# Even frames' odd features stacked as high and low halves, in an audio tower kernel

**Profile.** One profiled execution on the slowest core, in us unless ns is written; L12 is line 12 of the kernel. 1 busy time (PEld: TensorE's weight loads), 2 busy tenths in 40 slices (PEclk: granted clock), 3 DMA queues, 4 the chain that ended last, 5 costly groups with the idle time before them and its releaser, 6 DMA issues.

```text
span 202.6 us, 4063 instructions
## 1 busy us (share of the span) xinstructions
PE 193.7 (96%) x1354; PEld 159.4 (79%) x1354; DVE 130.4 (64%) x462; ACT 119.9 (59%) x216; POOL 42.8 (21%) x63
## 2 busy tenths in 40 slices
PE   7899999998899999999799999999999999999991
PEld 3899999994369969879669879789689699756651
DVE  1454444437636487999996787796836624569893
ACT  3454433335776676797299295493591798279430
POOL 2000000001412356274542622340100200020000
PEclk9999999999999999999999999999999999999999
DMA  5563530000000520708335034003005000004336
GB/s 149 124 150 70 121 70 7 0 0 2 2 3 0 115 40 3 144 14 81 78 78 81 0 78 79 0 0 78 2 16 65 0 2 3 0 0 151 127 124 206
DMA packets 34216, 11.46 MB, mean 57 GB/s; under 512 B 27128, under 2 KB 34136, under 8 KB 34200
## 3 DMA queue, kind: packets, MB, share of 16 engines
q1 hardware_dynamic: 33510, 10.61, 25.2%
q10 hardware_dynamic: 690, 0.65, 1.0%
HBM read 3.48 MB, written 3.06 MB: 32 GB/s over the span
## 4 chain that ended last, share of the span: by engine, by line
PE 71%; DVE 13%; POOL 4%; issue 4%; ACT 3%; DMA 3%; SPq 1%; DVEq 1%; POOLq 0%; ACTq 0%
PE bank L588 20%; PE bank L456 17%; PE bank L572 5%; PE bank L571 5%; PE bank L573 5%; PE bank L620 4%; PE bank L409 3%; PE bank L607 2%; DVE z L1059 2%; PE bank L608 2%; POOL h_halves L371 2%; DMA ht_halves<-h_halves 1%; DMA zt<-z_split 1%; POOL ln_rstd L397 1%; PE bank L426 1%
## 5 line engine op out<-in xcount | busy, mean ns | idle before, releaser
L588 PE MATMUL bank<-z,e 128*128 128x129 f32 (+1 forms) x576 | 68.1, 276 | 0.0
L588 PEld LDWEIGHTS bank<-z,e 128*128 128x128 f32 (+1 forms) x576 | 66.7, 190 | 0.9
L795 ACT ACTIVATE e<-bank,shift_c 128x746 f32<-128x746 f32 x48 | 42.4, 882 | 29.1 <-PE bank L573 26.8
L571 PE MATMUL bank<-zt 128*128 128x373 f16 x94 | 30.3, 322 | 1.3 <-DMA zt<-z_split 1.3
L572 PE MATMUL bank<-zt 128*128 128x373 f16 x96 | 30.9, 322 | 0.1
L573 PE MATMUL bank<-zt 128*128 128x373 f16 x96 | 30.9, 322 | 0.0
L847 ACT ACTIVATE g<-bank,fc_bias 128x374 f32<-128x374 f32 x32 | 15.7, 574 | 10.9 <-PE bank L608 10.9
L745 ACT ACTIVATE y<-bank,bias_c 128x373 f32 (+1 forms) x16 | 9.1, 572 | 20.1 <-PE bank L456 20.1
L391 POOL TENSOR_TENSOR ln_rstd<-ln_var,minus_half 128x6 f32<-128x6 f32 x8 | 10.9, 1358 | 43.8 <-DVE ln_mean L1022 43.8
L923 DVE BATCH_NORM_STATS2 bn<-y (+1 forms) x16 | 8.8, 548 | 17.1 <-ACT y L745 17.1
L810 ACT ACTIVATE n<-h,ln_off,ln_rstd 128x128 f32<-128x128 f32 x48 | 19.2, 482 | 0.0
(11 more groups left out here) (144 smaller groups left out, 308.7 us busy)
## 6 DMA issues: line engine op xcount, KB each, us to landing
out<-r SPq DMA_DIRECT2D x7, 256.0 KB
xin<-in_x SPq DMA_DIRECT2D x8, 160.0 KB
out<-r SPq DMA_DIRECT2D x7, 117.0 KB
xin<-in_x SPq DMA_DIRECT2D x8, 74.4 KB
xin<-in_x SPq DMA_DIRECT2D x16, 32.0 KB
fc_rows<-in_L_ffn_fc_w SPq DMA_DIRECT2D x1, 256.0 KB, 3.2
out<-r ACTq DMA_DIRECT2D x1, 256.0 KB
xin<-in_x SPq DMA_DIRECT2D x8, 29.2 KB
```

Source lines behind the costliest of these rows:

```text
L571: nc.tensor.matmul(dst, w_hi_z, zt[:, par, 0, 0:NP], start=True, stop=False)
L588: last = nc.tensor.matmul(o_ps[:, par, j * (C + 1):(j + 1) * (C + 1)], e[0:rows, k, tile_cols(i):tile_cols(i) + P], z[zu][0:rows, k, :], s ...
L795: nc.scalar.activation(e[:, i, 0:T].rearrange("p (a n) -> p a n", a=2), s_bufs[i % 3 if b >= 2 else i % 2], ACT.Exp, bias=shift_c[:, :]).t ...
```

**Old kernel.**

| what | value |
|---|---|
| median of three runs | 204.66 us (204.17 to 205.22) |
| the profiled execution, its own time | 204.47 us |
| its span in the trace | 202.6 us |
| TensorE busy | 193.7 us, 96% |
| VectorE, ScalarE, GpSimd busy | 130.4, 119.9, 42.8 us |
| products of the first layer, line 456 | 192 of them |
| granted TensorE clock | 1.0 |

**Reference program.**

```python
g = x[:, idx, :].reshape(B, 746, 400)         # x: 8 x 750 x 80, five frames in a window
y = relu(einsum('blk,ok->blo', g, W) + b)      # W: 128 x 400
h = (y - mean(y, (0, 1))) * rsqrt(var(y, (0, 1)) + 1e-5) * gamma + beta
n = layernorm(h)
h = h + softmax(n @ n.T) @ n                   # attention within each batch element
n = layernorm(h)
h = h + haar_ffn(n)                            # Haar transform, interpolation, two linear layers with gelu
```

**Change tried.** For even parity the 64 rows of odd features that matter are stacked twice in `xb_both`, the high half above the low half, and `w_both` holds their high weights twice. One product of 128 rows takes the place of two (96 rows, high weights with high and with low features). The low weights still meet all 96 rows of `xb_hi`, and odd parity is as before: 11 + 12 products for a frame. ScalarE makes one more copy for a frame and VectorE one more subtraction; ScalarE makes two copies of weights at the start. The hand-over of the first frame in two parts (`xa0_tr`, `xa0_hi_ok`) now holds for all frames. The second frame is transposed before the first frame's products with low weights, not after them.

```diff
@@ -38,6 +38,7 @@
 XW = P + SPAN * PB
 WPAD = D + P + SPAN * PF
 X_DMAS = 5
+HB = 2 * PB
 
 KC = HID // P
 CH = C // 2
@@ -80,6 +81,7 @@
 
         w_hi = sb("w_hi", [P, 2, SPAN + 1, C], F32R)
         w_lo = sb("w_lo", [P, 2, SPAN + 1, C], F32R)
+        w_both = sb("w_both", [P, C], F32R)
         fc1_t = sb("fc1_t", [C, HID])
         fc1_hi = sb("fc1_hi", [P, HID], F32R)
         fc1_lo = sb("fc1_lo", [P, HID], F32R)
@@ -90,6 +92,7 @@
         xa_lo = [sb(f"xa_lo{u}", [P, NPX + 1], F32R) for u in range(2)]
         xb_hi = [sb(f"xb_hi{u}", [SPAN * PB, NPE], F32R) for u in range(2)]
         xb_lo = [sb(f"xb_lo{u}", [SPAN * PB, NPE], F32R) for u in range(2)]
+        xb_both = [sb(f"xb_both{u}", [P, NPE], F32R) for u in range(2)]
         y = sb("y", [C, (B - 1) * T + TPAD])
         bn = sb("bn", [C, 2 * B + 1, 6])
         bn_part = sb("bn_part", [C, 2])
@@ -183,9 +186,10 @@
         wb_ok = sem("wb_ok")
         wt_tr = sem("wt_tr")
         w_hi_ok, w_lo_ok = sem("w_hi_ok"), sem("w_lo_ok")
+        w_both_ok = sem("w_both_ok")
         x_tr = sem("x_tr")
         x_hi_ok, x_lo_ok = sem("x_hi_ok"), sem("x_lo_ok")
-        xa0_tr, xa0_hi_ok = sem("xa0_tr"), sem("xa0_hi_ok")
+        xa_tr, xa_hi_ok = sem("xa_tr"), sem("xa_hi_ok")
         y_mm = sem("y_mm")
         y_ok = sem("y_ok")
         y_st = sem("y_st")
@@ -334,6 +338,7 @@
                 pool.memset(xa_lo[u][:, NPX:NPX + 1].bitcast(FP32), 0.0)
                 pool.memset(xb_hi[u][:, NP:NPE].bitcast(FP32), 0.0)
                 pool.memset(xb_lo[u][:, NP:NPE].bitcast(FP32), 0.0)
+                pool.memset(xb_both[u][:, NP:NPE].bitcast(FP32), 0.0)
             pool.memset(y[:, B * T:], 0.0)
             pool.memset(zt[:, :, :, NPE:], 0.0)
             pool.memset(e[:, :, T:], 1.0)
@@ -425,8 +430,7 @@
                 for j in range(NB):
                     last = nc.tensor.transpose(xa_ps[:, P * j:P * j + XROWS[j]], xin[u][0:XROWS[j], j, 0:P],
                                                ident[0:XROWS[j], 0:XROWS[j]])
-                if isinstance(b, int) and b == 0:
-                    last.then_inc(xa0_tr, 1)
+                last.then_inc(xa_tr, 1)
                 for j in range(NB):
                     last = nc.tensor.transpose(xb_ps[:, P * j:P * j + ROWS[j]], xin[u][0:ROWS[j], j, P:XW],
                                                ident[0:ROWS[j], 0:ROWS[j]])
@@ -438,29 +442,36 @@
                 for par in range(2):
                     if not (isinstance(b, int) and b == 0):
                         pe.wait_ge(y_ok, 2 * b - 1 + par)
-                    k = 0
+                    k, count = 0, 3 * (SPAN + 1) - (par == 0)
                     for w, (xa, xb), ready in ((w_hi, (xa_hi, xb_hi), x_hi_ok), (w_hi, (xa_lo, xb_lo), x_lo_ok),
                                                (w_lo, (xa_hi, xb_hi), None)):
                         first = isinstance(b, int) and b == 0 and par == 0 and k == 0
                         if par == 0 and ready is not None and not first:
                             pe.wait_ge(ready, b + 1)
+                        if par == 0 and ready is None and isinstance(b, int) and b == 0:
+                            pe.wait_ge(x_hi_ok, 1)
                         if ready is None and isinstance(b, int) and b == 0:
                             pe.wait_ge(w_lo_ok, par + 1)
                         for s in range(SPAN + 1):
                             if s < SPAN:
                                 lhs, rhs = w[:, par, s, :], xa[u][:, s:s + NPE]
+                            elif par == 0 and xa is xa_lo:
+                                lhs, rhs = w_both[:, :], xb_both[u][:, :]
+                                if isinstance(b, int) and b == 0:
+                                    pe.wait_ge(w_both_ok, 2)
+                            elif par == 0 and w is w_hi:
+                                continue
                             else:
-                                if first:
-                                    pe.wait_ge(x_hi_ok, 1)
                                 lhs, rhs = w[0:SPAN * PB, par, s, :], xb[u][:, :]
                             last = nc.tensor.matmul(y_ps[:, par, 0:NPE], lhs, rhs,
-                                                    start=(k == 0), stop=(k == 3 * (SPAN + 1) - 1))
+                                                    start=(k == 0), stop=(k == count - 1))
                             k += 1
                         if first:
                             transpose_w(1)
+                        elif par == 0 and w is w_hi and isinstance(b, int) and b == 0:
+                            transpose_x(1, 1, 0)
                     last.then_inc(y_mm, 1)
                     if par == 0 and isinstance(b, int) and b == 0:
-                        transpose_x(1, 1, 0)
                         pe.wait_ge(w_hi_ok, 2)
 
             pe.wait_ge(warm_ok, 1)
@@ -471,7 +482,7 @@
             transpose_w(0)
             transpose_x(0, 0, 0)
             pe.wait_ge(w_hi_ok, 1)
-            pe.wait_ge(xa0_hi_ok, 1)
+            pe.wait_ge(xa_hi_ok, 1)
             pe.wait_ge(cleared, 4)
             context_products(0, 0)
             with pe.Fori(0, B // 2 - 1) as i:
@@ -729,14 +740,15 @@
 
             def frames_hi(b, u):
                 if isinstance(b, int) and b == 0:
-                    act.wait_ge(xa0_tr, 1)
-                    nc.scalar.activation(xa_hi[u][:, 0:NPX], xa_ps, ACT.Copy).then_inc(xa0_hi_ok, 1)
-                    act.wait_ge(x_tr, 1)
+                    act.wait_ge(xa_tr, 1)
+                    nc.scalar.activation(xa_hi[u][:, 0:NPX], xa_ps, ACT.Copy).then_inc(xa_hi_ok, 1)
                 else:
-                    act.wait_ge(x_tr, b + 1)
+                    act.wait_ge(xa_tr, b + 1)
                     if not (isinstance(b, int) and b == 1):
                         act.wait_ge(y_mm, 2 * b - 2)
-                    nc.scalar.activation(xa_hi[u][:, 0:NPX], xa_ps, ACT.Copy)
+                    nc.scalar.activation(xa_hi[u][:, 0:NPX], xa_ps, ACT.Copy).then_inc(xa_hi_ok, 1)
+                act.wait_ge(x_tr, b + 1)
+                nc.scalar.activation(xb_both[u][0:HB, 0:NP], xb_ps[0:HB, :], ACT.Copy)
                 nc.scalar.activation(xb_hi[u][:, 0:NP], xb_ps, ACT.Copy).then_inc(x_hi_ok, 1)
 
             def relu(b):
@@ -747,6 +759,10 @@
 
             weights_hi(0)
             frames_hi(0, 0)
+            act.wait_ge(w_hi_ok, 1)
+            for at in (0, HB):
+                nc.scalar.activation(w_both[at:at + HB, :], w_hi[0:HB, 0, SPAN, :].bitcast(FP32), ACT.Copy)\
+                  .then_inc(w_both_ok, 1)
             weights_hi(1)
             frames_hi(1, 1)
             act.wait_ge(bias_in, 16)
@@ -907,13 +923,11 @@
                     wb[:, par, :, :], wpad[:, at:at + SPAN * PF].rearrange("p (s n) -> p s n", n=PF)[:, :, 0:PB])
             last.then_inc(wb_ok, 1)
             def frames_lo(b, u):
-                if isinstance(b, int) and b == 0:
-                    dve.wait_ge(xa0_hi_ok, 1)
-                else:
-                    dve.wait_ge(x_hi_ok, b + 1)
+                dve.wait_ge(xa_hi_ok, b + 1)
                 nc.vector.tensor_tensor(xa_lo[u][:, 0:NPX], xa_ps, xa_hi[u][:, 0:NPX].bitcast(FP32), ALU.subtract)
-                if isinstance(b, int) and b == 0:
-                    dve.wait_ge(x_hi_ok, 1)
+                dve.wait_ge(x_hi_ok, b + 1)
+                nc.vector.tensor_tensor(xb_both[u][HB:P, 0:NP], xb_ps[0:HB, :],
+                                        xb_hi[u][0:HB, 0:NP].bitcast(FP32), ALU.subtract)
                 nc.vector.tensor_tensor(xb_lo[u][:, 0:NP], xb_ps, xb_hi[u][:, 0:NP].bitcast(FP32), ALU.subtract)\
                   .then_inc(x_lo_ok, 1)
 
```

**After the run.** New time over old: 0.9958, so close to no change.

The median went from 205.01 to 203.91 us over 22 runs each, the runs of before having been taken again beside those of after. The two medians lie 1.10 us apart; the ratio of the two kernels' times, by which the gain is judged here, is 0.9958, with a 95% interval of 0.9947 to 0.9968, that is 0.86 us less (1.09 to 0.66). One run of before took 399.79 us, counts as slow and is not in the ratio. The profiled execution took 203.70 us with a span of 201.9 us, against 202.6 us before.

A forecast was written before the change was run, and what follows sets the result against it. TensorE was taken to bound the kernel while the frames are multiplied (12.00 to 45.20 us). The terms -1.20 + 0.55 - 0.20 = -0.85 us gave 203.8 us, range 203.2 to 204.7.

The forecast's parts named there:

- The product taken out is the gain: While TensorE multiplies the frames: one product of 24 per frame removed, on the path in seven frames, 7 x 0.172 = 1.20 us less.
- The first frame is late: First frame: one more ScalarE copy and VectorE subtraction start the low products near 8.25 us, 0.55 us late.
- The wait ahead of the third frame's transposes: Near 11.94 us: the 0.20 us wait should go, since the second frame's transposes come earlier among the products.
- Handing the frames over in parts shortens nothing that TensorE waits for: Over the frames' products: no gain from the hand-over; extra copy and subtraction (like ones 0.49 and 0.53 us) hidden behind products.
- The chain behind the last products shifts whole: Behind the last products: the ScalarE, VectorE and GpSimd chain, starting with the last product's eviction, shifts whole; no size of its own.
- The way to slower that the forecast named: Longer hole near 7.6 us lowers TensorE's granted clock for two frames, or later stages realign badly: about 206 us, chance 0.06.

**Why the prediction was right, and where its steps were not.**

The forecast was 203.8 us (a gain of 0.85 on the 204.66 us of the first three runs); measured were 203.91 us and a gain of 0.86 (0.66 to 1.09). The main step held, but three terms were missized or missing, and they cancelled: that the two gains agree to 0.01 us is luck.

**The product taken out is the gain: right.** The forecast took 0.172 us for one product of 24 in seven frames, 1.20 us in all, since TensorE was busy without a gap over these frames. The traces show 1.29 us less from the third frame's transposes to the end of the products, with 4.62 us on average from frame to frame instead of 4.81. This is the main cause: with one product for each frame put back into the changed kernel, the time rose to 205.25 us, a ratio of 1.0018 to the kernel before where the change has 0.9958, so eight products are worth 0.0060 x 205 = 1.23 us (about 0.9 to 1.6 by the two intervals), no less than the whole gain. A product of 128 rows took 334 ns like one of 96 rows (333), so stacking costs TensorE nothing.

**The first frame is late: right in kind, 0.14 us too small.** The forecast had the low products 0.55 us late, behind one more copy on ScalarE and one more subtraction on VectorE; the trace has 0.69. The term that was too small is that of VectorE's two subtractions. ScalarE's copy ended as forecast (7.34, which is 7.20 with the later start of 0.14 us taken off). From its end to the end of the second subtraction the forecast allowed 1.0 us (7.2 to 8.2), though its own two times of 0.53 add up to 1.06; the trace has 1.13 (7.34 to 8.47), since the two ran one after the other, 0.56 us apart (7.37 and 7.93) and each of 0.54. In the kernel before, two subtractions had started 0.47 us apart though each took 0.53 or more (6.50 and 6.97); nothing of that overlap was left here. The Trainium skill, page "VectorE: DVE Perf Modes", section "Two Vector instructions with no wait between them", states as a model that an instruction starts only when every earlier one has finished if its output starts in another group of 32 partitions than the last one's. The new subtraction writes from partition 64 and its neighbours from 0, and the trace agrees: the later one started 0.02 us after the end of the earlier (7.37 + 0.54 = 7.91). With the first frame left at 12 products the third frame's transposes started 5.30 us after the first product instead of 6.03, and the kernel took 203.68 us in six runs, ratio 0.9934 (0.9910 to 0.9958): about 0.5 us less than the change, though the two intervals touch.

**The wait ahead of the third frame's transposes: gone, but worth a fifth to a half of the 0.20 us forecast.** The 0.20 us were the idle time of the weight loader, and the product before it was still running in that time. The transposes started 0.22 us after the last product had started (11.73 to 11.95), against 0.18 where there is no wait (12.56 to 12.74): 0.04 us of it were TensorE's, and with the slower start of the frame behind it 0.1 us at most (4.85 us for that frame, 4.80 on average for the four behind it). To read such a wait, the matmul's own starts are to be taken and not the loader's idle time.

**"Handing the frames over in parts shortens nothing that TensorE waits for": wrong at the start.** It holds in the steady frames: with the stacked product and the old hand-over a frame took the same 4.61 us. But that kernel took 205.12 us, ratio 1.0013 (1.0000 to 1.0027), because TensorE waited 0.92 us for VectorE's subtractions of the second frame, which began only after ScalarE's third copy. The forecast counted the extra copy and subtraction of the second frame as hidden; they are hidden only since the frame is transposed earlier and handed over in parts; the runs do not part these two. Without them the gain would not have been there. By themselves they gave part of it: with all 12 products, but the new order and hand-over, the kernel took 0.3 to 0.5 us less than before (ratios 0.9987, 0.9968 to 1.0007, and 0.9976, 0.9960 to 0.9992, in two sets of runs). In its trace 0.16 us of that lies ahead of the second layer and 0.33 behind, in the part told next.

**"The chain behind the last products shifts whole": wrong by 0.2 us.** The part behind the first layer became 0.19 us shorter, 54.84 us instead of 55.03, and not through anything the change computes. The two new tiles move the later ones up in SBUF, and GpSimd's wait for a transpose by DMA went from 3.54 to 3.26 us. The kernel before with nothing but these tiles added waited 3.29 us; the whole change with the tiles allocated last waited 3.51 us. From issue to landing these transposes took 2.8 us (median of ten) with the old place and 2.5 or 2.6 with the new. What this is worth in the total is not settled: the ratios were 0.9989 (0.9975 to 1.0003) and 0.9965 (0.9951 to 0.9979), which allow nothing as well as 0.3 us. Why the transpose lands sooner stays open.

Added up, with the later start of 0.14 us taken off: to the third frame's transposes the traces show +0.65 us where the forecast had 0.55 - 0.20 = +0.35, over the steady frames -1.29 instead of -1.20, behind the first layer -0.19 instead of 0; the sum is -0.83 where the forecast had -0.85. The way to slower that the forecast named, a lower granted clock after the longer hole in the first frame, did not come: in the profiled execution the granted clock stayed at 1.00, its upper level, in every stretch, and the products behind the hole ran as before (three in 0.78 us after it, 0.76 before). Over the 22 runs of the change the mean granted clock of the span was 0.994 to 1.000, and over later runs of the kernel before as well. In the one trace here with a mean of 0.996 (12 products, new hand-over) it reads 1.00 until TensorE has done its last product and 0.50, the lower level, at the end.

**What to carry to other kernels.**

Where a matmul has unused rows, stacking a second small operand under the first removes a whole product at no cost to TensorE (here 0.17 us a frame while TensorE was busy throughout). Count the copies that feed the stack in the first tiles, where no slack has built up yet, and try the old form there (0.7 us less to the third frame's transposes here, and about 0.5 us of the total, which six runs do not settle). When a new tile is added, compare the later stages too, since a gain of some tenths may come from where tiles lie; allocating the new tiles last, or the tiles alone, told it apart here in the traces, not in the total times.

**What the runs showed that was not expected.**

A transpose by DMA landed about 0.25 us sooner or later by the place of tiles in SBUF: 3.26 to 3.29 us of waiting, and 2.5 or 2.6 us from issue to landing, in seven traces with the two new tiles allocated ahead of the later ones, which so lie some 3.5 KB of each partition higher; 3.51 to 3.54 and 2.8 us in three with the old place. Four kernels with the moved tiles (one product put back, the stack alone, the hand-over alone, the first frame as before) lasted a further 0.15 us less behind the first layer (54.64 to 54.70 us against 54.80 and 54.84); no run here explains that.

The executions of one kernel differ by over 1 us (204.04 to 205.45 for that of before), and part of that lies in the first 8 us. Two executions of the same kernel, the 12-product one with the new hand-over; the slower of them (205.36 us):

```profile
5.01 0.85 PE L420 MATMUL bank<-ident,wpad 128*128 128x128 f32 x3
...
5.87 0.83 PE L431 MATMUL bank<-ident,xin 128*128 128x128 f32 x3
```

and the faster (204.07 us):

```profile
4.89 0.49 PE L420 MATMUL bank<-ident,wpad 128*128 128x128 f32 x3
...
5.33 0.49 PE L431 MATMUL bank<-ident,xin 128*128 128x128 f32 x3
```

The same transposes take 0.85 and 0.49 us, though the granted clock of that stretch is given as 1.00, the upper level, in both. By the first products the slower execution is 0.67 us behind (7.32 against 6.65), nearly as much as the whole change moves. At the second layer's first transpose it is 1.29 us behind (46.13 against 44.84). Most of the rest comes at the fifth frame, whose transposes start 5.31 us after the fourth frame's (4.80 in the faster one), with a wait for its input:

```profile
22.79 0.54 PE L431 MATMUL bank<-ident,xin 128*128 128x128 f32 x3 [0.33 <-DMA xin<-in_x]
```

Of the ten traces only this one and that of the kernel with the first frame as before have this wait, and both had the slow transposes at the start. Why the transposes are slower there, and why the input comes late, stays open. A gain of half a per cent can't be read from one execution of this kernel.
